# One decoder layer in float32: experts in groups of four, part of the routing weights through a DRAM table, another order at the head

### What does this kernel compute?

```python
# x: (16, 128, 256); context: (16, 128, 128)
def attn(h):                       # 16 heads of 128, 4 key/value heads
    q, k, v = h @ Wq, h @ Wk, h @ Wv
    bias = sigmoid(q @ Wg) * (v @ Wd)          # one value per key and kv head
    logits = q k^T * scale + bias, kept where causal and bias > 0
    return softmax(logits) v @ Wo

def xattn(h, ctx):                 # 16 heads, rmsnorm on q and k, context keys
    ...
    return softmax(rms(q) rms(k)^T * scale) v @ Wo

def ffn(h):                        # 64 experts, inner width 64, the best 8 of each token
    probs = softmax(h @ router_w.T)
    top_vals, top_idx = top_k(probs, 8); top_vals /= sum(top_vals)
    comb = scatter(top_vals)                   # (tokens, 64), zero elsewhere
    for e in range(64):                        # dense: every expert for every token
        g, u = split(h @ gate_up[e].T)
        out += (silu(g) * u) @ down[e].T * comb[:, e]
    return out + sigmoid(h @ w_s) * shared_expert(h)

x = x + attn(ln(x)); x = x + xattn(ln(x), ctx); x = x + ffn(ln(x))
```

### Which lines change?

- Experts are taken in groups of four ("duos", 16 of them) instead of pairs; the shared expert, a pair of its own before, is a load of its own. A load is 128 x 1536 values instead of 128 x 768. There are seven raw buffers for them, five of them over the old queries and keys.
- `silu`, `product`, `weigh` and both splits now work on 512 columns at a time. `weigh` writes to PSUM, and both parts of the result are read from there. The lag of `down` falls from 7 pairs to 3 groups of four (then 2), the rings from 7 to 4 (gate and up weights) and 12 to 4 (down weights).
- The routing weights of the first three groups (12 experts) are spread by matmuls (`share`) from the turned weights; those of the others go through the DRAM table as before, written once for both sequences, and read in five batches.
- The first chunk of query weights is not split: it comes in two transfers and `whole_query` multiplies it as plain float32 with the whole x. x comes in two transfers on two queues. `fold_delta` moves behind `query(6)`.
- The gate products of the first attention are turned: the 4-column weights, widened to 32, are stationary and 256 tokens move, in four column groups of the array; one transfer and two small matmuls (`gather`) add the groups up.
- The order of work on every engine is another one, the splits are shared out differently between VectorE and GpSimd, and staging has eight buffers instead of four.

```diff
-LAG, LAST_LAG = 7, 2
-LAG_FALLS = 18
-AHEAD = 4
-FIRST_SHARES = 8
-GU_RING, DN_RING, ACT_RING, INNER_RING = AHEAD + 3, LAG + AHEAD + 1, LAG + 2, 4
+LAG, LAST_LAG, LAG_FALLS = 3, 2, 5
+TURNED_DUOS = 3
+BATCHES = [range(3, 6), range(6, 9), range(9, 12), range(12, 15), range(15, 16)]
+LOADS_BEFORE_TABLE, LOADS_BEFORE_READS, LOADS_BEFORE_THIRD = 9, 10, 14
+AHEAD = 2
+GU_RING, DN_RING, ACT_RING, PAIRED = 4, 4, 4, 2
...
-        gu_ps, sum_ps = [s_ps[0], s_ps[1], t_ps, job_ps[1], job_ps[0], out_ps], [o_ps, misc_ps]
+        gate_ps, up_ps, share_ps, sum_ps = [s_ps[0], t_ps], [s_ps[1], job_ps[1]], [job_ps[0], out_ps], [o_ps, misc_ps]
...
+                def duo(d):
+                    if LOAD_OF[d] == 0 and d >= EARLY_SLOTS:
+                        sp.wait_ge(sem["s_done"], 2 * UNITS)
+                    elif LOAD_OF[d] > 0:
+                        before = max(k for k in range(d) if SLOT_OF[k] == SLOT_OF[d])
+                        sp.wait_ge(sem["gu_lo"], 2 * before + 2)
+                        sp.wait_ge(sem["dn_lo"], before + 1)
+                    cols = DUO_COLS if d < DUOS else SHARED_COLS
+                    sp.dma_start(raw(d)[:, 0:cols], a["experts"][d] if d < DUOS else a["shared"]).then_inc(raw_loaded[SLOT_OF[d]], 16)
...
+                for d in range(LOADS_BEFORE_TABLE):
+                    duo(d)
+                write_table()
+                for d in range(LOADS_BEFORE_TABLE, LOADS_BEFORE_READS):
+                    duo(d)
+                read_shares(0), read_shares(1)
...
+                def gate_up_low(d):
+                    pool.wait_ge(sem["gu_hi"], d + 1)
+                    hi, lo = s["wgu"][d % GU_RING]
+                    for half_at in (0, HALF):
+                        nc.gpsimd.tensor_tensor(lo[:, half_at:half_at + HALF], raw(d)[:, half_at:half_at + HALF], f32(hi[:, half_at:half_at + HALF]),
+                                                ALU.subtract).then_inc(sem["gu_lo"], 1)
...
-                low(("wq", 0)), job("rows1", 0), low(("wq", 1)), take_delta(), low(("wq", 2)), whole_rows(), key_gain(), low(("wq", 3))
+                stats(0), moments(0), stats(1), moments(1), rows(0), rows(1), second_rows(), job("rows1", 0), low("wq", 1), low("wq", 2), low("wq", 3)
...
+                def whole_query(i):
+                    w = stage(("wq", 0))[:, i * KT * TOK:(i + 1) * KT * TOK].rearrange("p (k n) -> p k n", k=KT)
+                    for j in range(2):
+                        for kt in range(KT):
+                            mm = nc.tensor.matmul(job_bank(("q", i))[:, j * TOK:(j + 1) * TOK], w[:, kt, j * HD:(j + 1) * HD], s["x_whole"][:, kt, :],
+                                                  start=(kt == 0), stop=(kt == KT - 1), skip_group_check=True)
...
-                    for h in (2 * i, 2 * i + 1):
-                        for b in range(SEQS):
-                            nc.tensor.matmul(misc_ps[:, 2 * HKV * b:2 * HKV * b + HKV], s["q"][:, h, b * P:(b + 1) * P], s["wgd"][:, h, :],
-                                             start=(h == 0 and b == 0), stop=False, skip_group_check=True)
+                    for h in range(GATE_SETS):
+                        j = h % GROUPS
+                        moving = s["q"][:, h, :] if h < H else s["x_whole"][:, h - H, :]
+                        mm = nc.tensor.matmul(out_ps[j * WIDTH:(j + 1) * WIDTH, 0:TOK], s["wgd_wide"][:, h, :], moving, start=(h < GROUPS),
+                                              stop=(h >= GATE_SETS - GROUPS), skip_group_check=True, tile_position=(0, j * WIDTH))
...
+                def share(d):
+                    for j in range(2):
+                        if d < DUOS:
+                            first = 4 * d + 2 * j
+                            mm = nc.tensor.matmul(share_ps[d % 2][:, pair_of(j)], s["rows_of"][:, first:first + 2, :].rearrange("p e i -> p (e i)"), s["combT"][:],
+                                                  start=True, stop=True, skip_group_check=True)
...
-                keep_clock(5, s_ps[0])
-                turn_rows("rows1", 0), fold_delta()
-                query(0), query(1), gate(0), query(2), gate(1), query(3), gate(2), query(4), gate(3), query(5), gate(4), query(6), gate(5), query(7)
-                gate(6), gate(7), delta(), key(0), key(1), spread_masks(0), item(0), spread_masks(1), scores(0), value(0), scores(1), value(1)
+                warm_up(2), first_rows(0), first_rows(1), warm_up(1, P), whole_query(0), whole_query(1), query(2), query(3), query(4), query(5)
+                query(6), fold_delta(), query(7), gates_and_deltas(), key(0), gather(), key(1), value(0), spread_masks(0), scores(0), value(1)
...
-                logits(1), gate_up(0), gate_up(1), turn_weights(1), gate_up(2), gate_up(3)
-                for n in range(4, PAIRS + LAST_LAG):
-                    if n < PAIRS:
-                        gate_up(n)
-                    for m in due(n):
-                        down(m)
+                keep_clock(10, s_ps[1]), turn_rows("rows3", 1), ups_begin(), logits(1), ups_end(), gates(0), gates(1), turn_weights(1), ups(1)
+                share(0), table(), gates(2), ups(2)
+                for i in range(LAG, DUOS - 1):
+                    if i - LAG + 1 < TURNED_DUOS:
+                        share(i - LAG + 1)
+                    gates(i)
+                    ups(i)
+                    for m in due(i):
+                        down(m)
+                gates(DUOS - 1), ups(DUOS - 1), share(DUOS), gates(DUOS), down(DUOS - 3)
+                down(DUOS - 2), down(DUOS), down(DUOS - 1)
```

More of the change, by code:

```diff
@@ L34 @@
 BANK = 512
[L35 to L40, removed]
+GATE_UP = 4 * KT * P
+HALF = GATE_UP // 2
+DUO_COLS = GATE_UP + 2 * D
+SHARED_COLS = KT * P + D
+CHUNKS = ([("wq", g) for g in range(4)] + [("wk", 0), ("wvT", 0), ("wv", 0)] + [("wo", g) for g in range(4)]
+          + [("cwk", 0), ("ctx", 0), ("cwk", 1), ("cwq", 0), ("cwq", 1), ("fold", 0), ("fold", 1), ("cwq", 2), ("cwq", 3)]
+          + [("fold", j) for j in range(2, 8)])
 ATTN = ([("wq", g) for g in range(4)] + [("wvT", 0), ("wk", 0), ("wv", 0)] + [("wo", g) for g in range(4)] + [("cwq", g) for g in range(4)]
@@ L335, in slot_free @@
                         sp.wait_ge(sem["vd_folded"], 1)
+                    elif chunk == ("wq", 0):
+                        sp.wait_ge(sem["job_done"], JOB[("q", 1)] + 1)
                     elif name == "fold":
                         sp.wait_ge(sem["job_done"], JOB[("fold", g)] + 1)
-                    elif name == "expert":
-                        sp.wait_ge(sem["gu_lo"], g + 1)
-                        sp.wait_ge(sem["dn_lo"], g + 1)
                     else:
                         split_low_ready(sp, chunk)
[L344 to L353, removed]
@@ new lines, in _, with write_table, read_shares @@
+                split_low_ready(sp, ("cwq", 2)), split_low_ready(sp, ("cwq", 3))
+                sp.dma_start(s["router"][:].rearrange("p k n -> p (k n)"), a["router"]).then_inc(sem["router_loaded"], 16)
+                def write_table():
+                    sp.wait_ge(sem["table_taken"], 1)
+                    sp.dma_start(a["weight_table"], s["table"][:]).then_inc(sem["table_written"], 16)
+                def read_shares(k):
+                    if k == 0:
+                        sp.wait_ge(sem["table_written"], 16)
+                    if k >= 2:
+                        sp.wait_ge(sem["weighed"], BATCHES[k - 2][-1] + 1)
+                    first, last = BATCHES[k][0], BATCHES[k][-1] + 1
+                    for h in range(2):
+                        rows = a["weight_table"].rearrange("(d j h) t -> h d j t", j=2, h=2)[h, first:last]
+                        sp.dma_start(s["shares"][h * INNER:(h + 1) * INNER, FIRST_SLOT[k]:FIRST_SLOT[k] + last - first], rows.partition_broadcast(INNER)).then_inc(shares_in[k % 2], 16)
@@ new lines, in _ @@
+                for d in range(LOADS_BEFORE_TABLE):
[4 more added lines that the diff above has]
+                read_shares(0), read_shares(1)
+                for d in range(LOADS_BEFORE_READS, LOADS_BEFORE_THIRD):
+                    duo(d)
+                read_shares(2)
+                for d in range(LOADS_BEFORE_THIRD, DUOS + 1):
+                    duo(d)
+                read_shares(3), read_shares(4)
@@ new lines, in _ @@
+                item_norm(6), low("cwq", 3), item_norm(7), norm(3), item_norm(8), normalise(8), item_norm(9), normalise(9), item_norm(10)
+                item_norm(11), normalise(10), item_norm(12), normalise(11), spread_rows(), item_norm(13), item_norm(14), normalise(12), gate_up_low(0)
+                item_norm(15), normalise(13), normalise(14), norm(4), normalise(15), normalise(16), router_low(), norm(5), gate_up_low(1)
+                for d in range(2, DUOS):
+                    gate_up_low(d)
@@ new lines, in silu @@
+                def silu(d):
+                    act.wait_ge(sem["gates_done"], d + 1)
+                    need(act, sem["act_ready"], d - PAIRED + 1)
```

(81 more changed lines are left out.)

631 lines of the change are left out of this document (341 added, 290 removed).

### Where does the old version spend its time?

How to read it: one execution, slowest core, us unless ns; L and a number is a source line. 1 busy time by engine, 2 the same in 40 slices (tenths; PEclk the granted TensorE clock), 3 DMA queues, 4 the chain that set the end, 5 groups by cost and what they waited for, 6 DMA issues and landing times.

```text
span 256.1 us, 4318 instructions; the slowest of 8 cores (241.4 to 256.1 us)
## 1 busy us (share of the span) xinstructions
PE 215.9 (84%) x1481; PEld 201.5 (79%) x1481; DVE 174.0 (68%) x353; ACT 141.9 (55%) x374; POOL 107.6 (42%) x95
## 2 busy tenths in 40 slices
PE   3699799999999999999989696604937959999995
PEld 3599799979998898898968595604927958999994
DVE  1364336899989868988796630606818489999974
ACT  2454764397796766888886203604334356665541
POOL 1378865233435334555555401303323444555330
PEclk9999795999999999999999979765895999999999
DMA  5978775645022000000052468567576874544101
GB/s 133 273 243 231 259 203 171 189 122 189 7 78 82 20 0 4 1 3 0 1 172 81 104 86 178 158 108 196 76 263 98 137 258 130 162 144 123 61 3 41
DMA packets 18431, 30.66 MB, mean 120 GB/s; under 512 B 1510, under 2 KB 10858, under 8 KB 18410
## 3 DMA queue, kind: packets, MB, share of 16 engines
q1 hardware_dynamic: 18122, 30.29, 43.8%
q10 hardware_dynamic: 288, 0.11, 0.3%
HBM read 30.06 MB, written 0.33 MB: 119 GB/s over the span
## 4 chain that ended last, share of the span: by engine, by line
PE 44%; DMA 24%; DVE 17%; SPq 7%; issue 4%; ACT 3%; POOL 1%; DVEq 0%; ACTq 0%
DMA s_stage<-experts 10%; PE bank L91 10%; PE bank L93 9%; PE bank L92 9%; DMA s_stage<-attn 5%; DVE s_innerL L725 5%; DMA weight_table<-s_combT 4%; PE bank L931 4%; DMA s_share<-weight_table 4%; SPq L372 3%; PE bank L1015 3%; PE bank L904 3%; SPq L361 2%; DVE s_act L721 2%; DVE s_wdnL L704 2%
## 5 line engine op out<-in xcount | busy, mean ns | idle before, releaser
L704 DVE TENSOR_TENSOR s_wdnL<-s_stage,s_wdnH 128x256 fp32r<-128x256 f32 x31 | 26.2, 848 | 19.2 <-ACT s_wdnH L510 19.1
L91 PE MATMUL bank<-s_wdnH,s_innerL 128*128 128x256 f32 x62 | 19.7, 317 | 21.4 <-DVE s_innerL L725 21.4
L532 ACT ACTIVATE s_innerH<-s_act 128x256 fp32r<-128x256 f32 x31 | 12.5, 417 | 36.6 <-DVE s_act L721 36.3
L91 PEld LDWEIGHTS bank<-s_wdnH,s_innerL 128*128 128x128 f32 x62 | 12.8, 207 | 23.2 <-DVE s_innerL L725 23.2
L413 POOL TENSOR_TENSOR s_probs<-s_probs,s_rinv 128x512 f32<-128x512 f32 (+1 forms) x17 | 16.9, 998 | 23.5 <-DVE s_rinv L636 23.5
L419 POOL TENSOR_TENSOR s_item_rstd<-s_item_var,s_neghalf 128x4 f32<-128x4 f32 x16 | 16.4, 1023 | 18.1 <-DVE s_item_var L663 17.7
L725 DVE TENSOR_TENSOR s_innerL<-s_act,s_innerH 128x256 fp32r<-128x256 f32 x31 | 21.9, 717 | 2.8 <-ACT s_innerH L532 2.2
L721 DVE TENSOR_TENSOR s_act<-s_act,s_share 128x256 f32<-128x256 f32 x32 | 14.6, 469 | 12.9 <-DMA s_share<-weight_table 12.7
L92 PE MATMUL bank<-s_wdnL,s_innerH 128*128 128x256 f32 x62 | 18.4, 296 | 0.0
L93 PE MATMUL bank<-s_wdnH,s_innerH 128*128 128x256 f32 x62 | 18.3, 295 | 0.0
L461 ACT ACTIVATE s_q<-bank 128x512 f32<-128x512 f32 x16 | 9.5, 595 | 10.2 <-PE bank L93 6.1
(11 more groups left out here) (248 smaller groups left out, 833.7 us busy)
## 6 DMA issues: line engine op xcount, KB each, us to landing
s_stage<-experts SPq DMA_DIRECT2D x33, 384.0 KB, 3.6
s_stage<-attn SPq DMA_DIRECT2D x17, 512.0 KB, 5.3
s_stage<-fold SPq DMA_DIRECT2D x8, 384.0 KB, 3.5
s_share<-weight_table SPq DMA_DIRECT2D x4, 768.0 KB, 15.8
s_share<-weight_table SPq DMA_DIRECT2D x4, 256.0 KB, 7.6
s_X<-x SPq DMA_DIRECT2D x1, 256.0 KB, 3.7
s_stage<-ctx SPq DMA_DIRECT2D x1, 256.0 KB, 4.9
out<-s_X SPq DMA_DIRECT2D x2, 128.0 KB, 1.8
```

The costliest lines, as they stand in the source:

```text
L91: nc.tensor.matmul(out, ll, rh, start=start, stop=False, skip_group_check=True)
L532: nc.scalar.activation(s["inner"][0][:, n % INNER_RING, :], s["act"][:, n % ACT_RING, :], ACT.Copy).then_inc(sem["inner_hi"], 1)
L704: nc.vector.tensor_tensor(s["wdn"][1][:, n % DN_RING, :], stage(("expert", n))[:, DOWN:WCOLS], f32(s["wdn"][0][:, n % DN_RING, :]), ALU.su ...
```

### How fast was the old version?

| | before |
|---|---|
| times of three runs | 257.75, 263.32, 264.45 us |
| median | 263.32 us |
| span of the profiled execution, slowest core | 256.1 us (the cores: 241.4 to 256.1) |
| PE busy | 215.9 us (84%) |
| DVE busy | 174.0 us (68%) |
| ACT busy | 141.9 us (55%) |
| POOL busy | 107.6 us (42%) |
| mean granted clock of the slowest core | 0.927 |
| HBM read | 30.06 MB |

### Faster or slower?

Change in run time: -18.6%.

The changed kernel takes 211.04 us (median of 4 runs, 210.53 to 211.64); before, 263.88 us (257.75 to 268.55, 4 runs). The ratio is 0.814, 95% interval 0.804 to 0.823. It is built on undisturbed runs alone, in which the kernel before stands at 211.04 / 0.8136 = 259.4 us. The spans of the profiled executions are 256.1 and 209.0 us (the cores now 205.4 to 209.0), 47.1 us apart.

The account below looks back on a forecast made before the run. The prediction took waits through the routing table and late expert loads to bound the expert stage, with TensorE pacing it afterwards. It summed 256.1 - 34 (stage) + 6 (competing transfers) - 7 (head) = 221, so 223 us, range 211 to 239.

Parts of the forecast that it names:

- the wait for the routing table and the expert loads near it: Expert stage: table write of 9.94 us, read of 9.64, expert loads of 13.74 and 11.77 hold up TensorE.
- TensorE would set the pace afterwards: Expert stage after the change: TensorE paces it, 4.6 us a group with waits, 74 us for sixteen.
- the head: Before the first scores: later delta product (3.6 us), wider gate products and shorter splits gain 7 us, all on the path.
- the 6 us given back: Expert stage: 6 us added back for expert loads and table reads that still compete.
- 0.123 us a matmul: Expert stage: TensorE's pace from 77 matmuls in 9.45 us, 36 a group, so 4.4 us a group.
- from 4.4 to 4.6 us for waits: Expert stage: each group of four taken at 4.6 us with waits, so 74 us for sixteen groups.
- The tail: End of the expert stage: 3 us added, in an end at about 222 us.
- The start of the stage: Expert stage: starting near 142 us with 3 us for routing.
- the gain forecast in the stage: Expert stage: ends at about 222 us, 34 us below the span of 256.1.
- just under TensorE: Expert stage: VectorE, full before, gets half as many instructions, twice as wide, and PSUM outputs, landing just below TensorE.
- take perhaps half: Head: gate products, 8.1 us of 4-column work, become 18 wide ones taking perhaps half.

### Why was the prediction right on the side and too high by 12 us?

The prediction said 223 us with a range from 211 to 239; the kernel takes 211.0 us, at the lower edge. It said that the wait for the routing table and the expert loads near it held TensorE, that TensorE would set the pace afterwards, and that the rest would come from the head. That was so. In the spans it summed to a gain of 35 us, and 47.1 were measured. The 12 us between are two terms: the 6 us given back for transfers that compete did not come, and the head gave 14.6 us where it had 7. The expert stage took off 1.5 us of that again; its length came out near its figure, but by two errors that cancel.

**The main cause of the gain is the table route.** Before, the routing weights went to DRAM and back in a queue shared with the expert loads, and the first multiply by them came 28 us after the first expert product. With that route left out of the kernel before, it took 236.2 us, 27 us less, and its expert stage 83.8 us where it had been 109.0. The late expert loads went with it, so they hung on the wait or on the table's reads and were not a second cause. The change gets this in two ways. Twelve experts' weights are spread by matmuls: with these too read from the table the changed kernel takes 221.1 us, 10.1 more. And the table's transfers are not held up by loads: with three buffers in place of seven they were, and weights came late, for 25.0 us together, 8.5 of which went when the transfers were moved forward.

**The pace of the stage.** The prediction took 0.123 us a matmul from a stretch in which TensorE still waited for VectorE, and rounded four experts up from 4.4 to 4.6 us for waits. A group of four takes 4.32 us, 0.120 us a matmul, and there are no waits; over sixteen groups the term was 4.5 us too high. The tail was too low by as much: 3 us were set for all that is not the sixteen groups, and of the stage's 76.5 us 7.4 are not (76.5 less 16 times 4.32), the shared expert and the output among them. So 77 us against 76.5 is luck. The start of the stage in the kernel before was put at 145 us and was 147.1, which made the gain forecast in the stage 34 us where 32.5 were measured.

**VectorE's relief** was foreseen as barely enough, "just under TensorE". VectorE did bound the kernel before behind the table: with the table and the multiply by the weights both left out, the stage fell from 83.8 to 75.5 us and TensorE was full. It had lost its time beside GpSimd: 1.52 us for an operation on 256 columns with both inputs in SBUF, 0.41 us without GpSimd, twice for every two pairs. That is an estimated 2.2 us of the 5.13 us that two pairs took with the table gone. The change halves the number of such operations, moves one to a PSUM input, lays VectorE's work otherwise beside GpSimd's, and VectorE has 1.3 to 3.6 us of 10 to spare. Wide operations and PSUM inputs are not the whole of it, though. With VectorE's operations back in halves of 256 columns and on SBUF inputs the changed kernel took 214.1 us, 3.1 more, and its stage 79.4 us against 76.5. The down weights' low part then cost 489 ns and not 900 or more, and GpSimd's subtractions cost VectorE 1.5 us for four experts and not 2.2: the new order of the two engines' work had stayed.

**The 6 us given back** for loads and table reads that compete did not come. TensorE waits for nothing longer than 0.6 us from 132 us on, with the DMA engines up to 1.08 busy by the profile and 304 GB/s: with seven buffers no load is late.

**The head** was put at 7 us and gave 14.6. The step that failed is "take perhaps half" for the gate products: the turned ones, in four column groups, take 1.9 us where 8.1 us were busy before. And the clock was left out of the sum. Before, it was 0.50 from 28 to 30 us and from 38 to 44 us, right behind 4-column products, and from 20 to 50 us this cost an estimated 5 us (TensorE's busy time in each 10 us, times what the clock of 0.89, 0.84 and 0.75 lacks of 1.00); it is 1.00 there after. With the old gate products put back alone, all of them in one stretch, the kernel took 223.8 us, 12.7 more, with the clock at 0.50 from 26 to 41 us and the first scores at 48.1 us, where they start at 34.7 in the changed kernel. How the 14.6 us divide between the gates, the later delta product and the new order wasn't measured apart.

Together: in the spans, 256.1 - 209.0 = 47.1 us are 25 us of table route, 7 us of VectorE's pace and 14.6 us ahead of the stage. The first two are the differences of stage lengths of 109.0, 83.8 and 76.5 us.

### What carries over to other kernels?

A small transfer on the critical path must not stand in a queue behind large loads that wait for a free buffer: look at when the queue issues it, not only at how long it takes, and give the loads buffers enough or move the transfer ahead of them. If a value can be spread over partitions by a matmul from what is on the chip, do that for the first uses and let DRAM serve the later ones. Take the pace of an engine from a stretch in which it waits for nothing, and by the distance of two like instructions rather than by a count in a window. Turn products with a handful of moving columns: here they cost 8.1 us of their own before, and the 256-column products behind them ran at half clock. And where VectorE and GpSimd work side by side, look at which operations of the one are stretched by the other before counting on their number or width.

### What did the runs show of the hardware that was not expected?

- With the old gate products in one stretch, TensorE's granted clock stood at 0.50 while the profile counts 5.00 us busy of 5.00, all of it 128x4 products; it had been 0.76 in the 5 us before and came back to 1.00 near 46 us, behind 5 us of 256-column products. The Trainium skill, page "TensorE: Matmul & The Clock Gate", section "The HAM clock gate (the "warmup" mystery)", says that the clock follows how busy TensorE has been; here it was low although the profile's busy share was full.
- A 33 KB write to DRAM took 9.94 us before, with the DMA engines busy at a share of 0.80 from 150 to 160 us, and a 64 KB one 1.97 us in the run with all groups by the table, at a share of 0.07 from 138 to 144 us.
- VectorE's 128x256 subtraction took 0.41 us alone and 1.52 us beside GpSimd, and with one input in PSUM a 128x512 one stayed at 0.68 us beside GpSimd.
